# Last layer: the turned one-hots in 16 bits, and queries and shifts through TensorE in three 16-bit parts

**Trace summary.** One profiled execution on the slowest core, in us unless ns is written; L12 is line 12 of the kernel. 1 busy time (PEld: TensorE's weight loads), 2 busy tenths in 40 slices (PEclk: granted clock), 3 DMA queues, 4 the chain that ended last, 5 costly groups with the idle time before them and its releaser, 6 DMA issues. The chain is left out here.

```text
span 18676.9 us, 357130 instructions
## 1 busy us (share of the span) xinstructions
PE 12586.5 (67%) x89676; PEld 11774.4 (63%) x89677; DVE 12350.6 (66%) x40180; ACT 7630.6 (41%) x23224; POOL 10240.5 (55%) x10138
## 2 busy tenths in 40 slices
PE   0211358677777677777677776477777768888887
PEld 0111137577777577777667766367777757777776
DVE  8979977588888588888711111268888745555554
ACT  0000136355555355555444443045555524444442
POOL 1643630366666366666467776356666635555553
PEclk8555666698998788888899998588888868888876
DMA  0000000211111422222477776322212422222223
GB/s 7 1 17 1 2 6 0 56 48 47 48 47 47 39 49 48 47 48 47 44 231 242 242 244 195 29 53 48 48 48 48 45 49 76 77 76 76 76 74 53
DMA packets 569423, 1251.07 MB, mean 67 GB/s; under 512 B 197214, under 2 KB 232372, under 8 KB 567348
## 3 DMA queue, kind: packets, MB, share of 16 engines
q0 software_dynamic: 353280, 764.27, 19.8%
q1 hardware_dynamic: 215220, 478.93, 7.4%
HBM read 994.07 MB, written 248.40 MB: 67 GB/s over the span
## 5 line engine op out<-in xcount | busy, mean ns | idle before, releaser
L823 POOL DMA_INDIRECT e0f_rows<-table,e0f_idx x1856 | 1821.9, 982 | 1851.1 <-ACT e0f_idx L838 953.4
L1821 POOL DMA_INDIRECT e_rows<-kv_rows,e_idx x1856 | 1833.8, 988 | 1689.1 <-PE e_sum_ps L1947 880.0
L823 POOL DMA_INDIRECT e_rows<-table,e_idx x1856 | 1802.8, 971 | 1254.2 <-issue 568.6
L823 POOL DMA_INDIRECT e0b_rows<-table,e0b_idx x1856 | 1827.7, 985 | 1118.7 <-issue 547.9
L1436 POOL DMA_INDIRECT e_rows<-h_rows,e_idx x1856 | 1806.8, 973 | 888.4 <-issue 539.8
L1538 DVE TENSOR_TENSOR gat_acc<-gat_acc,e_sum_ps 128x128 f32 x464 | 133.4, 288 | 1749.7 <-PE e_sum_ps L1505 1741.5
L942 DVE CUSTOM_DVE_ANT_0 e0f_junk<-e0f_es_ps,e0f_far 128x512 bf16<-128x512 f32 x1856 | 1204.2, 685 | 129.6 <-ACT e0f_far L853 62.2
L942 DVE CUSTOM_DVE_ANT_0 e_junk<-e_es_ps,e_far 128x512 bf16<-128x512 f32 x1856 | 1204.1, 685 | 114.0 <-ACT e_far L853 57.2
L942 DVE CUSTOM_DVE_ANT_0 e0b_junk<-e0b_es_ps,e0b_far 128x512 bf16<-128x512 f32 x1856 | 1204.2, 685 | 113.3 <-PE e0b_es_ps L898 64.0
L913 PE MATMUL e0f_sum_ps<-e0f_rows,e0f_hot 128*128 128x132 f32 x3712 | 612.5, 314 | 665.0 <-DVE e0f_rows L981 664.6
L913 PE MATMUL e0b_sum_ps<-e0b_rows,e0b_hot 128*128 128x132 f32 x3712 | 634.7, 322 | 597.0 <-DVE e0b_rows L981 596.5
(11 more groups left out here) (528 smaller groups left out, 35770.2 us busy)
## 6 DMA issues: line engine op xcount, KB each, us to landing
kv_rows<-e_both SPq DMA_DIRECT2D x403, 528.0 KB
e_raw<-in_edge_attr SPq DMA_DIRECT2D x403, 256.0 KB
e_raw<-in_edge_attr_n SPq DMA_DIRECT2D x403, 256.0 KB
e0f_rows<-table,e0f_idx POOLq DMA_INDIRECT x1856
e0b_rows<-table,e0b_idx POOLq DMA_INDIRECT x1856
e_rows<-h_rows,e_idx POOLq DMA_INDIRECT x1856
e_rows<-table,e_idx POOLq DMA_INDIRECT x1856
e_rows<-kv_rows,e_idx POOLq DMA_INDIRECT x1856
```

The costliest lines, as they stand in the source:

```text
L823: nc.gpsimd.indirect_dma_start(rows[:, r, j, :], None, table[:, :], bass.IndirectOffsetOnAxis(ap=idx[:, r, j:j + 1], axis=0)).then_inc(s_r ...
L1821: nc.gpsimd.indirect_dma_start(rows[:, r, j, :], None, kv[:, :], bass.IndirectOffsetOnAxis(ap=idx[:, r, j:j + 1], axis=0)).then_inc(s_rows ...
```

**Starting point.**

| what | value |
|---|---|
| median of 3 runs | 18713.24 us (18664.58 to 18730.6) |
| the profiled execution's own time | 18678.59 us |
| its span | 18676.9 us |
| PE busy over the span | 12586.5 us (67%) |
| DVE busy over the span | 12350.6 us (66%) |
| busy from 16000 to 16500 us (edge stage of the last layer) | PE 410.65, PEld 373.66, DVE 280.65, ACT 211.15, POOL 277.15 us |
| granted TensorE clock from 16000 to 16500 us | 0.82 of full |
| `ask`, L1911, PE | x3712 matmul instructions, 779.4 us busy |

**Reference program.**

```python
h = jnp.maximum(_layernorm(x, axis=-1), 0.0)
q = (h @ Wq.T + bq).reshape(n, HEADS, DH)
k = (k_edges @ Wk.T + bk).reshape(e, HEADS, DH)
v = (v_edges @ Wv.T + bv).reshape(e, HEADS, DH)
score = jnp.einsum('ehd,ehd->eh', q[dst], k) * SCALE     # dst: the node of an edge
m = jax.ops.segment_max(score, dst, num_segments=n)
ex = jnp.exp(score - m[dst])
s = jax.ops.segment_sum(ex, dst, num_segments=n)
w = ex / (s[dst] + 1e-16)
weighted_v = (v * w[..., None]).reshape(e, DIM)
aggr = jax.ops.segment_sum(weighted_v, dst, num_segments=n)
x = x + aggr @ Wo.T + bo
```

**Patch.**

`hot_t` becomes 16-bit (ones and zeros). The node stage stores the queries as three 16-bit parts, each the rounded remainder of those before it, and the shift's bias apart in float32. `ask` adds three 16-bit products for each tile in PSUM. After the two `new_shift` of a pair, a new VectorE function `split` makes three 16-bit parts of both new shifts; `look_up` waits for it, brings the three parts to the edges side by side, and `logits` sums them before it subtracts.

```diff
-        proj = Project(nc, ctx, const, tag + "proj", h, qx[:, :], qb[:, :], QW, 3)
+        proj = Project(nc, ctx, const, tag + "proj", h, qx[:, :], qb[:, :], QW, 9)
...
                 def take(i):
                     for bank in range(3):
                         ps, n0, n = proj.products(bank)
-                        nc.vector.tensor_scalar(queries[:, bass.ds(i * proj.B + n0, n), :], ps, 1.0, None,
-                                                ALU.mult).then_inc(proj.s_taken, 1)
+                        b = bass.ds(i * proj.B + n0, n)
+                        high = queries[:, b, 0:1, :].rearrange("p b o d -> p b (o d)")
+                        nc.vector.tensor_copy(bias[:, b, :], ps[:, :, D:QW]).then_inc(proj.s_taken, 1)
+                        nc.vector.tensor_copy(high, ps[:, :, 0:D]).then_inc(proj.s_taken, 1)
+                        dve.wait_ge(proj.s_taken, i * proj.per + (proj.per + 3 * bank + 2))
+                        nc.vector.tensor_tensor(acc[:, b, 0:D], ps[:, :, 0:D], high, ALU.subtract).then_inc(proj.s_taken, 1)
                 proj.vector(dve, take)
+                st.did(nc.vector.tensor_copy(queries[:, :, 1, :], acc[:, :, 0:D]))
+                st.wait()
+                st.did(nc.vector.tensor_tensor(queries[:, :, 2, :], acc[:, :, 0:D], queries[:, :, 1, :], ALU.subtract))
+                st.wait()
                 st.did(nc.vector.memset(acc[:, :, :], 0.0))
...
-            hot_t = h[:, RU * G:(RU + U) * G, :].rearrange("p (r j) n -> p r (j n)", r=U)
+            hot_t = h[:, RU * G:RU * G + U * G // 2, :].rearrange("p t n -> p (t n)").bitcast(BF16).rearrange("p (r n) -> p r n", r=U)
...
+        new_parts = sb("new_parts", [P, U, 3, H3], BF16)
+        rest = sb("rest", [P, 2, H3])
+        found = sb("found", [P, G, H3])
...
         def looked_up(r):
-            return new_ps[:, r % 2, 0:G * H3].rearrange("p (j h) -> p j h", j=G)
+            return new_ps[:, r % 2, 0:G * 3 * H3].rearrange("p (j c h) -> p j c h", j=G, c=3)
...
                     for j in range(G):
-                        mm = pe.matmul(query_ps[:, j * D:(j + 1) * D], hot_t[:, r % U, j * P:(j + 1) * P],
-                                       queries[:, bass.ds(b, 1), 0:D].rearrange("p b q -> p (b q)"), start=True, stop=True)
+                        for c in range(3):
+                            mm = pe.matmul(query_ps[:, j * D:(j + 1) * D], hot_t[:, r % U, j * P:(j + 1) * P],
+                                           queries[:, bass.ds(b, 1), c, :].rearrange("p b q -> p (b q)"), start=c == 0, stop=c == 2)
                     mm.then_inc(s_query_ps, 1)
...
-                def look_up(k, r):
-                    pe.wait_ge(s_new, k + 1)
+                def look_up(k, r, pair):
+                    pe.wait_ge(s_parts, pair + 1)
                     for j in range(G):
-                        mm = pe.matmul(looked_up(r)[:, j, :], hot_t[:, r % U, j * P:(j + 1) * P], new[:, r % U, :],
-                                       start=True, stop=True)
+                        mm = pe.matmul(looked_up(r)[:, j, :, :].rearrange("p c h -> p (c h)"), hot_t[:, r % U, j * P:(j + 1) * P],
+                                       new_parts[:, r % U, :, :].rearrange("p c h -> p (c h)"), start=True, stop=True)
                     mm.then_inc(s_look, 1)
...
-                            look_up(k + (1 + n), (r + 1 + n) % RU)
+                            look_up(k + (1 + n), (r + 1 + n) % RU, pair + 1)
...
-                    bias_b = queries[:, bass.ds(b, 1), D:QW].rearrange("p b h -> p (b h)")
+                    bias_b = bias[:, bass.ds(b, 1), :].rearrange("p b h -> p (b h)")
...
+                def split(b, r):
+                    at_pass(ps, b, 3)
+                    two = slice(r % U, r % U + 2)
+                    dve.wait_ge(s_new, b * 2 + 2)
+                    ps.did(nc.vector.tensor_copy(new_parts[:, two, 0, :], new[:, two, :]))
+                    ps.wait()
+                    ps.did(nc.vector.tensor_tensor(rest[:, :, :], new[:, two, :], new_parts[:, two, 0, :], ALU.subtract))
+                    ps.wait()
+                    ps.did(nc.vector.tensor_copy(new_parts[:, two, 1, :], rest[:, :, :]))
+                    ps.wait()
+                    nc.vector.tensor_tensor(new_parts[:, two, 2, :], rest[:, :, :], new_parts[:, two, 1, :], ALU.subtract
+                                            ).then_inc(s_parts, 1)
+                    end_pass(ps)
                 def logits(k, r):
                     dve.wait_ge(s_look, k + 1)
-                    nc.vector.tensor_tensor(z[:, :, :], score[:, r, :, 1:M], looked_up(r), ALU.subtract).then_inc(s_z, 1)
+                    nc.vector.tensor_reduce(found[:, :, :], looked_up(r).rearrange("p j c h -> p j h c"), AX.X, ALU.add
+                                            ).then_inc(s_found, 1)
+                    dve.wait_ge(s_found, k + 1)
+                    nc.vector.tensor_tensor(z[:, :, :], score[:, r, :, 1:M], found[:, :, :], ALU.subtract).then_inc(s_z, 1)
 
                 def messages(k, r):
                     dve.wait_ge(s_w, k + 1)
...
                             blocks[r + 1 + n] = block_of(k + (1 + n))
                             new_shift(k + (1 + n), (r + 1 + n) % RU, blocks[r + 1 + n], pair + 1)
+                        split(pair + 1, (r + 1) % RU)
                     if ahead:
```

More of the change, by code:

```diff
@@ L1711, in _, with attention_nodes @@
                 dve.wait_ge(s_v, 3)
-def attention_nodes(nc, const, tag, x, h, qx, qb, queries, shift, acc):
+def attention_nodes(nc, const, tag, x, h, qx, qb, queries, bias, shift, acc):
     with Phase(nc) as ctx:
@@ L1745, in _, with attention_edges @@
                 st.wait()
-def attention_edges(nc, const, tag, order, group_block, kv, queries, shift, acc, h):
+def attention_edges(nc, const, tag, order, group_block, kv, queries, bias, shift, acc, h):
     M = 1 + H3
@@ L1761, in attention_edges @@
             hot = h[:, 0:RU * G, :].rearrange("p (r j) n -> p r j n", r=RU)
-            hot_t = h[:, RU * G:(RU + U) * G, :].rearrange("p (r j) n -> p r (j n)", r=U)
+            hot_t = h[:, RU * G:RU * G + U * G // 2, :].rearrange("p t n -> p (t n)").bitcast(BF16).rearrange("p (r n) -> p r n", r=U)
         else:
             hot = sb("hot", [P, RU, G, P])[:, :, :, :]
-            hot_t = sb("hot_t", [P, U, G * P])[:, :, :]
+            hot_t = sb("hot_t", [P, U, G * P], BF16)[:, :, :]
         apart = sb("apart", [P, G * P])
@@ L1802, in attention_edges @@
         s_new, s_look = sem("shift_ready"), sem("shift_looked_up")
+        s_part_step, s_parts, s_found = sem("part_step"), sem("shift_parts"), sem("shift_found")
         s_drop, s_scale, s_z, s_w = sem("drop_ready"), sem("scale_ready"), sem("z_ready"), sem("w_ready")
@@ L1972, in _ @@
                 for r in range(2):
-                    look_up(r, r)
+                    look_up(r, r, 0)
                 pairs_loop(pe, group)
@@ L1977, in _ @@
             def _(dve):
-                sh, tp = Steps(dve, s_shift_step), Steps(dve, s_top)
+                sh, tp, ps = Steps(dve, s_shift_step), Steps(dve, s_top), Steps(dve, s_part_step)
                 nc.vector.memset(score[:, :, :, 0], 1.0).then_inc(s_ones, 1)
@@ L2095, in _ @@
                     new_shift(r, r, block_of(r), 0)
+                split(0, 0)
                 pairs_loop(dve, group)
@@ L2201, in program @@
             wo, qx, qb = sb("wo", [P, D]), sb("qx", [P, QW]), sb("qb", [1, QW])
-            queries, shift, acc = sb("queries", [P, NB, QW]), sb("shift", [P, NB, H3]), sb("acc", [P, NB, ROW3])
+            queries, bias = sb("queries", [P, NB, 3, D], BF16), sb("bias", [P, NB, H3])
+            shift, acc = sb("shift", [P, NB, H3]), sb("acc", [P, NB, ROW3])
             turned_weights(nc, const, "w3_", [(a["L3_gnn_Wo"], wo[:, :])])
             query_weights(nc, const, "wq_", a["L3_gnn_Wq"], a["L3_gnn_bq"], a["L3_gnn_bk"], qx, qb)
-            attention_nodes(nc, const, "n3_", x, h, qx, qb, queries, shift, acc)
-            attention_edges(nc, const, "e3_", by_source, source_groups, kv_rows, queries, shift, acc, h)
+            attention_nodes(nc, const, "n3_", x, h, qx, qb, queries, bias, shift, acc)
+            attention_edges(nc, const, "e3_", by_source, source_groups, kv_rows, queries, bias, shift, acc, h)
             attention_finish(nc, const, "f3_", x, h, acc, a["L3_gnn_bv"], wo, a["L3_gnn_bo"])
```

**Estimate beforehand.** It took one chain through four engines, none full, run 232 times, as the bound. About +0.5 us per pair gave +115 us, the node stage about 20: +135 on 18,713, so 18,850 us, range 18,640 to 19,060.

**Effect.** The kernel now needs 3.8% more time.

The changed kernel takes 19430.46 us (median of 4 runs, 19408.56 to 19455.15) against 18716.15 us for the kernel before: a ratio of 1.0384, 95% interval [1.0368, 1.0399], or 714 us slower. 714 us over 232 pairs are 3.1 us for each pair. The profiled execution of the changed kernel has a span of 19453.1 us.

A forecast was written before the change was run, and what follows sets the result against it.

The forecast's parts named there:

- the longer pause of TensorE: Last layer's edge stage: TensorE's longer pause may stretch slow-clock work, adding 0.2 us per pair.
- the odd ask: Edge stage, a pair's ask of 1.15 us: as twelve 16-bit products it takes 0.7 to 1.0 us, 0.3 us won.
- the added reduce before the logits: Edge stage, VectorE: the added reduce is hidden, so it got no time in the sum.
- The wait for the split: Both look-ups wait for four VectorE steps, 1.0 to 1.3 us, plus about 0.25 us for the shift's write-back.
- The even ask: Edge stage, a pair's ask of 2.07 us: 0.35 us won, little more because the messages end only 0.4 us before.
- The look-ups: Edge stage: eight products at 0.08 us replace the second look-up's 1.06 us, 0.4 us won.
- The node stage: Two passes over 6,272 elements at 6.7 us each, and smaller copies: about 20 us added.
- the prediction's sum: Edge stage, per pair: 1.15 + 0.25 + 0.2 - 0.3 - 0.35 - 0.4 = about +0.5 us.
- the other side: Split costs 0.8 us, 16-bit asks and look-ups win 1.4: pairs 0.5 us sooner, about 18,620 us; chance of faster 0.20.

**Why the prediction was right in its direction and wrong in its size.**

It forecast 18,850 us and slower; the kernel took 19,430 us, 714 us slower instead of 135. As far as the runs show, the direction was luck: it came from two things that the forecast had priced at 0.2 us per pair and at nothing.

**The main cause.** The granted clock of TensorE in the last layer's edge stage fell from 0.83 to 0.53, so that float32 matmuls which the change does not touch took up to twice as long: the node product 3.42 us instead of 1.89, each add-up 2.1 instead of 1.1. With eight matmuls without a use put in front of each pair's look-ups, where TensorE waits 2.7 us for VectorE's shift updates and split, the clock was 0.81 and the time 18,817 us: 613 of the 714 us came back by adding work.

**The failed step.** The prediction put "the longer pause of TensorE may also stretch slow-clock work" at 0.2 us per pair. From one lap before (16701 to 16715 us) to one after (17016 to 17033 us), the steps that hold the float32 matmuls grew by 1.98, 0.83 and 0.25 us, and the odd ask, which was to win 0.3 us, lost 0.35: twelve 16-bit products took 1.50 us at the low level, where the eight float32 instructions had taken 1.15 us at the high one. With the pause filled the same ask took 0.98 us. So the clock cost 3.1 us in that lap and turned one gain into a loss; the prediction had 0.2.

**A second step that failed.** The prediction called the added reduce before the logits hidden. The loop's body holds four pairs. Each time it jumps back, 55 times in all, VectorE stands idle about 2.5 us ahead of that reduce, and the lap (one pair) takes 20.29 us on average where the others take 16.74: about 195 us, an estimate. TensorE's add-up waits only 19.7 us for the messages in 2,900 us, but 53.3 us more lie one step earlier, where the running maximum is turned back. The idle time is there in the three kernels that have the reduce, and in none of the three without it (the kernel before, the one with the split alone, the one with the 16-bit matmuls alone). Why VectorE stops there is not shown; no run has the reduce without the split.

**What held, and what only looks so.** The wait for the split: the step from the second new shift to the look-ups takes 1.39 us, as the forecast's 1.4 said; but 0.22 us of it were there before, so 1.17 us were added where the sum had about 1.4 (its terms come to 0.55 us, which it rounded to 0.5). The even ask won 0.35 us, the forecast's number by another way: the messages were to bound the step, but they end at 17030.70 us, 0.68 us before the add-up starts, and the slow ask and the turning back bound it. With the pause filled the step takes 1.15 us instead of 2.11. The look-ups won 0.67 us where 0.4 was forecast, since both of a pair take 0.39 us together. The node stage held: from the last pass of the layer norm to the first turned one-hot it takes 143.4 us instead of 125.5, 18 us more where 20 was forecast.

**Added work or clock.** Compared at a like clock, the laps in which the loop does not start anew did not get 0.5 us longer, as the prediction's sum had it. With nearly all matmuls at the low level they take up to 17.2 us, where such a lap took 18.2 us before. With the pause filled and the clock high, the quick ones take 12.7 us with the added work in them; most laps before took 13.7 us, with the even ask at the low level. That speaks for the way that the prediction gave to the other side, each pair ending 0.5 us sooner; the clocks compared are like, not equal.

**The parts of the time.** With the 16-bit matmuls alone and the new shift handed over in one 16-bit part, the kernel took 18,576 us: 135 us faster than before. The split with the pause filled took 241 us more (18,817). That is not the split's wait in every lap: the laps in which the loop does not start anew take 13.79 us with the split and the filled pause and 13.78 us on average without the split (at clocks of 0.81 and 0.75), while the lap in which it does takes 18.04 us, and 55 times 4.25 us are about 234 us, an estimate. Without the filled pause, 613 us more are lost with the clock. With the split alone on the float32 kernel the time was 19,748 us, at a clock of 0.68.

**What pulls the clock.** Not the pause alone and not the lighter matmuls alone: 16-bit without the split has 0.75, float32 with the split 0.68, both together 0.53. The same eight matmuls put into the middle of TensorE's busy stretch left the pause at 2.8 us and still gave 0.76, though at 19,489 us, because there they lie on the chain. By what exact rule the chip decides stays open here. The Trainium skill, page "TensorE: Matmul & The Clock Gate", section "HAM oscillation — how this bites in real kernels", describes a loop whose short matmul bursts between waits lose the clock in every round. The lap here has the wait (2.74 us) and the low clock (0.53), but no short bursts: TensorE is busy 372 of 500 us, and with waits of 2.79 and 3.27 us the clock was 0.76 and 0.68.

**The sign that was there.** The kernel before showed the same float32 ask once at 1.15 and once at 2.07 us within one lap: it was already falling to the low level behind its two waits of 0.8 us ahead of the look-ups, and climbing back. Its trace also held the price. The lap between these two node products ran nearly all its matmuls at the low level:

```profile
16979.30 3.42 PE L1933 MATMUL e_node_ps<-e_final,h 128*128 128x9 f32 x16
...
16997.52 1.85 PE L1933 MATMUL e_node_ps<-e_final,h 128*128 128x9 f32 x16
```

It took 18.2 us, where most took 13.7. A change that makes the pause longer and the work around it lighter should have been priced with all matmuls of the lap at the low level: 4.5 us per pair, or about 1,040 us, belonged in the range.

**What to carry to other kernels.**

When one matmul shows two durations within a lap, the lap lives on the edge of the clock, and a change must be priced at both levels for every matmul of the lap, not only for those it edits. Making TensorE's work lighter and its waits longer can cost more than either saves: look at the granted clock of the stage first. Where a wait cannot be removed, matmuls without a use that fit into it can be worth more than they cost (here 613 us, though the kernel stayed 106 us slower than before the change), while the same matmuls on the chain were worth nothing. And one lap is not the loop: compare the mean lap, and look at the lap in which the loop starts anew by itself.

**What was unexpected of the hardware.**

- Twelve 16-bit 128x128 products with their weight loads took 0.98 us at the high clock and 1.50 us at the low one, 82 and 125 ns each; eight float32 instructions for the same four tiles took 1.15 and 2.07 us. At the low level the 16-bit form is 0.57 us cheaper, at the high one only 0.17 us.
- Eight 16-bit look-up products with 24 columns took 0.39 us in all, 16 float32 ones with 8 columns 2.1 us at the high clock and 3.58 us behind a pause of 3.27 us.
- In the three kernels with the reduce ahead of the logits, VectorE stands idle about 2.5 us at its first step whenever the loop jumps back, and the profile names nothing that it waits for; the three without it show no such idle time there.
- The clock of a stage is not its speed: at 0.75 the kernel with 16-bit matmuls and no split was faster than the float32 kernel at 0.83, and at 0.76 the one with the added matmuls on the chain was 769 us slower than the float32 kernel.
